# Weighting the experts' outputs behind the second product, with tokens on partitions and per-token norm factors

## The chip, the cores and the metric

The kernel is one program on one core of a Trainium2 chip. The metric is the device time of one execution in microseconds (us); smaller is better. The kernel before takes 1721.18 us, the median of three runs (1718.86 to 1728.28).

## The reference, cut to what matters

A Fourier operator of four layers turns 64 images of 64 x 64 into a field `h` of the same size; with 32 rows of text per image it gives 6144 tokens of 64 features. Two blocks follow, an attention over all tokens and a layer of eight experts with two chosen per token. The change touches these two blocks alone.

```python
h = concat([operator(x), txt], axis=1)            # 64 x 96 x 64
h = h + attn(layernorm(h))
h = h + ffn(layernorm(h))

def attn(feats):                                  # all 6144 tokens
    f = l2norm(feats.reshape(-1, 64))
    a = softmax(f @ f.T) @ f
    return l2norm(0.8 * f + 0.2 * a)

def ffn(x):                                       # W1: 8 x 64 x 128, W2: 8 x 128 x 64
    logits = x @ Wg + bg + bias
    vals, idx = top_k(logits, 2)
    combine = (one_hot(idx, 8) * softmax(vals)[..., None]).sum(1)
    hid = relu(einsum('td,edh->teh', x, W1) + b1)
    y = einsum('teh,ehd->ted', hid, W2) + b2
    return einsum('ted,te->td', y, combine)
```

## The kernel before

`operator_stage` (lines 143 to 879) computes the operator; the change does not touch it. `token_stage` (from line 880) holds `h` and the text as 48 token tiles (NT) of 128 tokens on partitions and 64 features along the free axis: `tok`. There are five engine programs, each in its own written order, and semaphores between them; no scheduler decides anything.

**Prelude.** DVE centres, scales and normalizes `tok` to `f` in two halves of 24 tiles; PE transposes `f` twice into `ft` (L1244), ACT (L1188) and DVE (L1053) copy it out. `scale_of_weights` (L1055 to L1077, with two small PE steps, L1251 and L1253) finds a power of two for splitting the expert weights into fp16 high and low parts. POOL first sets `wt32` and `wth` to zero (L987, L988).

**Attention.** 288 steps of `scores` (L1261) and `mix` (L1270), six chunks of 1024 queries by 48 key tiles, with the exponentials on ACT (L1195). Behind each chunk DVE copies the result (L1081), PE turns it (L1278), DVE copies it to `att` (L1083).

**Between attention and experts.** Whole-tensor norms on DVE in two halves of 1536 elements per partition (L1088 to L1111, squares and roots on ACT at L1179 and L1175); `z` is split into fp16 high and low (`zhl`) and transposed by PE (L1304); the gate product for all 48 tiles (L1311); the ranking of the logits for all tiles (L1120 to L1142); the transposition of the weights `cw` (L1320) with their copies and splits (L1150, L1151, L1215, L1216).

**Expert loop.** Six passes over 1024 tokens, features on partitions. For each expert PE makes the first product in fp16 (L1341: two weight parts by 512 columns, for each of two halves), broadcasts the token weights over 128 partitions (L1350), ACT applies bias and relu (L1227), DVE multiplies hidden values by weights (L1161), and PE makes the second product in fp32, both halves side by side on the array's columns (L1329), accumulating over experts in one PSUM bank. The bias `b2` enters through L1355. A pass ends with a copy (L1164), four transposes (L1363), the residual sum (L1167) and an output DMA (L979).

Of the kernel before, what the change touches and what calls it, by code (L numbers as in the profile page):

```python
# [7 lines left out]
ALU = mybir.AluOpType  # L8
# [5 lines left out]
P = 128  # L14
# [865 lines left out]
def token_stage(nc, A, h_d, out):  # L880

    with ExitStack() as ctx:
# [3 lines left out]
        def sem(name):  # L886
# [5 lines left out]
        SCALE = 256.0  # L892
        WSCALE = 1024.0
# [4 lines left out]
        z = att  # L898
        zhl = sb("zhl", [P, NT, 2, D], F16)
        ft = sb("ft", [P, NT * P])  # L900
        zx = sb("zx", [P, NT * P], F16)
        e = sb("e", [P, 4, 1024])
        ot = sb("ot", [P, 512])
        rs = sb("rsum", [P, NT, NC])
        st = sb("st", [P, 8, NT])
        idt = sb("idt", [P, P])
        idh = sb("idh", [P, P], F16)
        self32 = sb("self32", [P, E * P])
        sel = sb("sel", [P, E * P], F16)
        w1 = sb("w1", [P, E, HID])  # L910
        w1h = sb("w1h", [P, 2, E, HID], F16)
        w2 = sb("w2", [P, E, D])
        wgt = sb("wgt", [P, E])
        wgh = sb("wgh", [P, 2, E], F16)
        wscl = sb("wscl", [P, 8])
        ones = sb("ones_tok", [1, P])
        b1 = sb("b1", [P, E])
        b2 = sb("b2", [P, 2, P])
# [5 lines left out]
        wt32 = sb("wt32", [P, NT * P])  # L924
        wth = sb("wth", [P, NT * P], F16)
        wscale, wunscale = wscl[:, 5:6], wscl[:, 6:7]
        hb = e[:, 0:2, :].rearrange("p a (b n) -> p a b n", b=2)
        hw = e[:, 2:4, :].rearrange("p a (b n) -> p a b n", b=2)
        ps = ctx.enter_context(nc.psum_tensor("ps_tok", [P, 8, 512], F32))

        ld, small, chain, rooted = sem("ld"), sem("small"), sem("chain"), sem("rooted")
        sp_passed = sem("sp_passed_tok")
        to_root, root_ok = sem("to_root"), sem("root_ok")
        to_square, square_ok = sem("to_square"), sem("square_ok")
        peak_ok, row_mm, one_ok, all_mm, w1_ok = (sem(n) for n in (
            "wpeak_ok", "wrow_mm", "wone_ok", "wall_mm", "w1_ok"))
        wt_hi = sem("wt_hi")
        idh_ok, split_ok = sem("idh_ok"), sem("split_ok")
# [5 lines left out]
        zt_ok = [sem("zt_ok0"), sem("zt_ok1")]  # L944
        z_ok, zt_mm, lg_mm, cw_ok, wt_mm, wt_ok = (sem(n) for n in (
            "z_ok", "zt_mm", "lg_mm", "cw_ok", "wt_mm", "wt_ok"))
        h_mm, h_ok, wb_mm, hw_ok, y_mm, y_ok, yt_mm, o_ok, o_st = (sem(n) for n in (
            "th_mm", "th_ok", "wb_mm", "hw_ok", "ty_mm", "ty_ok", "yt_mm", "o_ok", "o_st"))
        N_LD, N_SMALL = 4, 11

        def prime(eng, *sems):

            for s in sems:
                eng.sem_inc(s, 1)
# [4 lines left out]
        def _(sp):  # L959
# [6 lines left out]
            sp.wait_ge(rooted, 1)  # L966
            for dst, src in (
                    (self32[:, :], A["table"][:, T_SEL:T_END]),
                    (w1[0:64, :, :], A["ew1"].rearrange("e c h -> c e h")),
                    (w1[64:P, :, :], A["ew1"].rearrange("e c h -> c e h")),  # L970
                    (w2[:, :, :], A["ew2"].rearrange("e h c -> h e c")),
                    (wgt[0:64, :], A["wg"]), (wgt[64:P, :], A["wg"]),
                    (b1[:, :], A["eb1"]), (b2[0:E, 0, 0:D], A["eb2"]), (b2[0:E, 1, D:], A["eb2"]),
                    (bgb[:, 0, :], A["bg"]), (bgb[:, 1, :], A["bias"])):
                sp.dma_start(dst, src).then_inc(small, 16)
            ov = out.rearrange("b (r t) d -> (b r) (t d)", r=2)
            with sp.Fori(0, NC) as q:
                wait_alone(sp, o_ok, q + 1 + 1, sp_passed)
                sp.dma_start(ov[:, bass.ds(q * 8 * D, 8 * D)], tok[:, bass.ds(q * 8, 8), :].rearrange("p t d -> p (t d)")  # L979
                             ).then_inc(o_st, 16)  # L980
            sp.wait_ge(o_st, 16 * NC)

        @block.gpsimd
        def _(pool):
            g = nc.gpsimd
            g.memset(b2[:, :, :], 0.0)
            g.memset(wt32[:, :], 0.0)  # L987
            g.memset(wth[:, :], 0.0).then_inc(rooted, 1)  # L988
# [4 lines left out]

        @block.vector
        def _(dve):
            prime(dve, ot_ok, att_ok, hw_ok, y_ok, o_ok)
# [22 lines left out]
            n_square = [0]  # L1019

            def squares(T):

                n_square[0] += 1
                dve.wait_ge(square_ok, n_square[0])
                return v.tensor_reduce(st[:, 1, T], tmp[:, T, :], AX.X, ALU.add)  # L1025

            def variance(T):

                then(squares(T))
                root(v.tensor_scalar(st[:, 2, T], st[:, 1, T], 1.0 / D, 1e-5, ALU.mult, ALU.add))  # L1030

            dve.wait_ge(ld, 16 * N_LD)
            v.tensor_copy(idh[:, :], idt[:, :]).then_inc(idh_ok, 1)
            for T in HALVES:
                center(tok, f, T)
            for T in HALVES:
                variance(T)
            for half, T in enumerate(HALVES):
# [4 lines left out]
                then(v.tensor_scalar(st[:, 4, T], st[:, 4, T], 1e-12, None, ALU.max))  # L1043
                then(v.reciprocal(st[:, 5, T], st[:, 4, T]))
                then(v.tensor_tensor(st[:, 4, T], st[:, 5, T], st[:, 3, T], ALU.mult))
                v.tensor_tensor(f[:, T, :], f[:, T, :], wide(st[:, 4, T]), ALU.mult).then_inc(split_ok, 1)
            for i in range(E):
                v.memset(order[:, i:i + 1], float(E - i))

# [45 lines left out]
            for T in HALVES:  # L1095
                root(squares(T))
# [329 lines left out]
```

## Time and profile before

| | us |
|---|---|
| median of three runs | 1721.18 |
| the profiled execution's own time | 1732.64 |
| its span, first to last instruction | 1730.8 |
| operator stage and loads | 0 to 929 |
| prelude of the token stage | 929 to 962 |
| attention | 962 to 1515 |
| norms, gate, ranking, transposes | 1515 to 1589 |
| expert loop | 1589 to 1726 |
| end | 1726 to 1731 |

The stages are read from the timeline, by the first and last instruction of the lines named above. The mean granted clock of TensorE over the span was 0.934 of full speed; the engine has two levels, 1.2 and 2.4 GHz, which a profile shows as 0.50 and 1.00. The profiled execution is 11.5 us longer than the median of the runs.

### The profile page before, as it was taken

Reading aid. Unit: us, or ns where it says so; the run is one execution under the profiler, and the core shown is the slowest. Engines: PE = TensorE matmul, PEld = TensorE weight load, DVE = VectorE, ACT = ScalarE, POOL = GpSimd, SP = SyncE. Lnnn points to the kernel's source line nnn. Section 1 sums busy time; section 2 is a strip of 40 time slices with the busy share of each in tenths; the row PEclk is TensorE's granted clock in tenths of the full one; section 3 lists DMA queues with packets and bytes.
Section 4 is the critical chain, followed back from the end, with each engine's and each line's share of the span. In section 5 each row is a group of like instructions: output and inputs, shape, how many; then the busy total and the mean of one; then the engine's idle time right before and its main releaser. Section 6 shows DMA issues by size and latency. Waiting matters only on the chain. (4 is left out here: it accounts for less than half of the span.)

```text
span 1730.8 us, 39915 instructions
## 1 busy us (share of the span) xinstructions
PE 1483.7 (86%) x17161; PEld 558.2 (32%) x17161; DVE 837.9 (48%) x903; ACT 787.1 (45%) x1115; POOL 287.6 (17%) x395
## 2 busy tenths in 40 slices
PE   3769899898999989877861999999999999915998
PEld 1524243342433434243211433333333333302332
DVE  2358887888788888765874100000000000096554
ACT  0225444453454545443441555555555555524554
POOL 3715143150523416040002000000000000000000
PEclk9979999999999999877885999999999999957999
DMA  4634646464555646543102000000000000000000
GB/s 82 172 62 126 147 132 157 103 183 103 153 140 133 172 105 178 120 134 79 25 10 75 1 1 0 1 0 1 0 1 1 1 1 1 1 0 0 13 12 12
DMA packets 108813, 113.98 MB, mean 66 GB/s; under 512 B 66452, under 2 KB 95348, under 8 KB 107368
## 3 DMA queue, kind: packets, MB, share of 16 engines
q1 hardware_dynamic: 93288, 73.76, 17.8%
q0 software_dynamic: 15360, 37.77, 8.2%
q8 instruction: 134, 2.20, 0.6%
q14 instruction: 31, 0.25, 0.1%
HBM read 75.69 MB, written 35.80 MB: 64 GB/s over the span
## 5 line engine op out<-in xcount | busy, mean ns | idle before, releaser
L1195 ACT ACTIVATE e<-ps_tok 128x1024 f32<-128x1024 f32 x288 | 292.0, 1019 | 245.5 <-PE ps_tok L1261 245.5
L432 ACT ACTIVATE r<-ps 128x2048 f32<-128x2048 f32 x128 | 240.3, 1877 | 297.9 <-PE ps L754 293.4
L553 DVE STREAM_TRANSPOSE rt<-r 128x2048 f32<-128x2048 f32 x128 | 291.4, 2278 | 4.2 <-ACT r L432 2.6
L1261 PE MATMUL ps_tok<-ft 64*128 64x512 f32 x1152 | 288.8, 620 | 0.0
L1270 PE MATMUL ps_tok<-e,f 128*64 128x512 f32 x1152 | 278.7, 605 | 0.0
L1081 DVE COPY ot<-ps_tok 128x512 f32<-128x512 f32 x6 | 4.1, 691 | 531.1 <-PE ps_tok L1270 531.1
L754 PE MATMUL ps<-field,tab 24*64 24x512 f32 x2048 | 152.7, 651 | 24.3 <-ACT r L432 19.2
L568 DVE STREAM_TRANSPOSE field<-ps 128x1024 f32<-128x1024 f32 x128 | 157.9, 1234 | 27.2 <-PE ps L743 26.3
L1261 PEld LDWEIGHTS ps_tok<-ft 64*128 64x128 f32 x1152 | 100.4, 188 | 185.2 <-ACT e L1195 111.2
L743 PE MATMUL ps<-zt,tab 48*64 48x192 f32 x2048 | 119.7, 350 | 31.2 <-DMA zt<-modes_scratch 14.7
L782 PE MATMUL ps<-rt,gsel 128*32 128x512 f32 x1024 | 137.9, 661 | 4.6 <-DVE qacc L562 3.2
L371 POOL TENSOR_SCALAR wch<-wch,tab 128x384 f32<-128x384 f32 x96 | 120.4, 1255 | 78.0 <-DMA wch<-in_fwt 57.5
L1270 PEld LDWEIGHTS ps_tok<-e,f 128*64 128x64 f32 x1152 | 69.9, 136 | 188.4 <-issue 148.1
L523 DVE STREAM_TRANSPOSE tt<-ps 128x512 f32<-128x512 f32 x192 | 123.8, 683 | 12.8 <-PE ps L629 11.1
L363 POOL DMA_DIRECT2D wch<-in_fwt x96 | 56.9, 593 | 428.6 <-PE ps L709 428.3
L629 PE MATMUL ps<-r,tab 64*32 64x512 f32 x1536 | 108.6, 606 | 14.7 <-DVE qacc L562 14.7
L743 PEld LDWEIGHTS ps<-zt,tab 48*64 48x64 f32 x2048 | 73.2, 140 | 104.3 <-issue 50.8
L395 ACT COPY zc<-ps 128x384 f32<-128x384 f32 x96 | 45.9, 478 | 128.5 <-PE ps L709 128.5
L365 POOL DMA_DIRECT2D wch<-in_fwt x192 | 100.1, 527 | 5.0 <-issue 4.7
L1227 ACT ACTIVATE e<-ps_tok,b,wscl 128x512 f32<-128x512 f32 x96 | 69.5, 773 | 68.8 <-PE ps_tok L1341 68.8
L709 PEld LDWEIGHTS ps<-spec,wch 64*64 64x64 f32 x4608 | 83.1, 137 | 53.7 <-issue 48.0
L709 PE MATMUL ps<-spec,wch 64*64 64x32 f32 x4608 | 87.8, 221 | 4.5 <-ACT r L432 2.0
(170 smaller groups left out, 1139.4 us busy)
## 6 DMA issues: line engine op xcount, KB each, us to landing
wch<-in_fwt POOLq DMA_DIRECT2D x96, 192.0 KB, 3.2
wch<-in_fwt POOLq DMA_DIRECT2D x192, 96.0 KB, 3.6
modes_scratch<-zo SPq DMA_DIRECT2D x96, 192.0 KB, 3.2
rs<-new_modes_scratch SPq DMA_DIRECT2D x72, 192.0 KB
new_modes_scratch<-rr SPq DMA_DIRECT2D x24, 432.0 KB
zt<-modes_scratch SPq DMA_DIRECT2D x16, 576.0 KB, 8.6
zt<-modes_scratch SPq DMA_DIRECT2D x16, 288.0 KB
zt<-modes_scratch SPq DMA_DIRECT2D x32, 144.0 KB
```

The lines of the kernel that those rows point to most:

```text
L371: g.tensor_scalar(cols, cols, tab[:, T_SG:T_SG + 1], None, ALU.mult).then_inc(w_neg, 1)
L432: nc.scalar.activation(r[:, n % 2, :, :], ps[:, 0:4, :], ACT.Relu).then_inc(r_ok, 1)
L523: last = v.transpose(tt[:, slot, :, j, :, :].rearrange("p b o c -> p b (o c)"), ps[:, 6 + j, :].rearrange("p (xo n x) -> p n xo x", xo=8, ...
L553: v.transpose(rt[:, n % 3, :, :], r[:, n % 2, :, :]).then_inc(rt_ok, 1)
L568: v.transpose(field[:, n % 2, :, :, :, :].rearrange("p xo j n x -> p (j n) xo x"), ps[:, 4:6, :].rearrange("p j (n c) -> p (j n) c", c=32) ...
L709: last = mm(ps[64 * h:64 * h + 64, a, HB * k:HB * k + HB], wch[rows, c % 4, 64 * ky:64 * ky + 64], spec[rows, m, half, HB * ky:HB * ky + H ...
L743: last = mm(dst[:, :, :, 12 * ri:12 * ri + 12], ea[unit % 2][ri][rows, :], src, start=True, stop=True)
L754: last = mm(ps[64 * j:64 * j + 64, q, :].rearrange("p (xo n) -> p xo n", xo=8), db[rows, :], src, start=True, stop=True)
L782: last = mm(ps[32 * w:32 * w + 32, 6, :], gsel[:, 2 * l + g, :], src, start=(g == 0), stop=(g == 1))
L1195: nc.scalar.activation(e[:, n % 4, :], ps[:, bank:bank + 2, :].rearrange("p a n -> p (a n)"), ACT.Exp, accum_out=rs[:, n % NT, n // NT:n / ...
L1261: last = mm(ps[:, bank + h, :], ft[rows, j * P:j * P + P], ft[rows, i0:i0 + 512], start=True, stop=True)
L1270: last = mm(ps[64 * h:64 * h + 64, 4, :], f[:, j, :], e[:, n % 4, 512 * h:512 * h + 512], start=(j == 0), stop=(j == NT - 1))
```

## The change

The token stage from the prelude on is rewritten; the sums stay those of the reference.

- **Norms by factors.** DVE forms, per attention chunk, the dot products f.att and att.att per token (`products`, L1094 to L1101). Behind the attention, `weights` (L1103 to L1136) works out per-token factors alone, for the first 40 tiles and later for the last 8, with two roots on ACT each time; `normalized(c)` (L1142 to L1145) then makes `zz` of one chunk of 8 tiles as alpha f + beta att. POOL adds the residual of the attention (`grow`, L1013 to L1016).
- **Chunk by chunk.** Transposition of `zz` (`turn_z`, L1372), the copy `turned` on ACT (L1237), `gate` (L1381), `ranked` (L1152 to L1167) and `combined` (L1172 to L1177) are done for one chunk at a time, from the second chunk on inside the expert loop of the chunk ahead.
- **First product in fp32.** `up(quad, pair)` (L1402): 512 tokens, two experts side by side on the array's rows (64 features each), no fp16 parts. `hidden` on ACT (L1285) is the relu.
- **Second product with tokens on partitions.** `down(quad, pair)` (L1414): the hidden values, 128 x 128, are the stationary operand, and the expert's 64 columns of weights move. One result per expert and token tile stays in PSUM. `weighted` on DVE (L1184) multiplies 1024 of them per partition by the token weights, `reduced` (L1199) sums over the eight experts, `finish` on POOL (L1021) adds to `tok`.
- The bias `b2` comes through `shift` (L1388) and `shift_out` (L1394), added by `shifted` on DVE (L1191).
- `scale_of_weights`, the broadcast L1350, the zeroing of `wt32` and `wth` and the copy `idh` are gone; the output goes out in 12 DMAs instead of 6.
- PSUM banks 0 to 3 are two slots of two banks, used in turn by `up`, `turn_z`, `gate` and `shift`: user number s waits until user s - 2 has been read out (`slot`, L1362).

```diff
+            def weights(T):
...
+                then(v.tensor_reduce(s, sums, AX.X, ALU.add))
+                then(v.reciprocal(s, s))
...
+                root(v.tensor_copy(k, q))
...
+                dve.wait_ge(root_ok, n_root[0])
...
+            def normalized(c):
...
+                v.tensor_tensor(zz[:, c % 2, :, :], f[:, T, :], wide(mixw[:, 0, T]), ALU.mult)
+                part = tmp[:, 16 + 8 * (c % 2):24 + 8 * (c % 2), :]
+                then(v.tensor_tensor(part, att[:, T, :], wide(mixw[:, 1, T]), ALU.mult))
+                v.tensor_tensor(zz[:, c % 2, :, :], zz[:, c % 2, :, :], part, ALU.add).then_inc(z_ok, 1)
+            def ranked(c):
...
+                dve.wait_ge(lg_mm, c + 1)
+                last = v.tensor_tensor(L.rearrange("p (i r) e -> p r i e", r=2),
+                                       ps[:, bank:bank + 2, 0:4 * E].rearrange("p r (i e) -> p r i e", e=E),
+                                       bgb[:, 0, :][:, None, None, :].broadcast_to([P, 2, 4, E]), ALU.add)
+                last.then_inc(slot_free[slot_g(c) % 2], 1)
...
+            def weighted(quad, half):
+                T, bank, E4 = slice(4 * quad, 4 * quad + 4), 4 + 2 * half, slice(4 * half, 4 * half + 4)
+                dve.wait_ge(y_mm, 4 * quad + 2 * half + 2)
+                v.tensor_tensor(prod[:, :, E4, :], ps[:, bank:bank + 2, :].rearrange("p a (b e d) -> p (a b) e d", b=2, e=4),
+                                cw[:, T, E4, None].broadcast_to([P, 4, 4, D]), ALU.mult).then_inc(y_free[half], 1)
+            attended(NC - 1)
+            weights(EARLY)
+            normalized(0)
+            products(NC - 1)
+            weights(LATE)
+            ranked(0)
+            combined(0)
+            for c in range(NC):
+                weighted(2 * c, 0)
+                if c + 1 < NC:
+                    normalized(c + 1)
+                shifted(c)
+                weighted(2 * c, 1)
+                reduced(2 * c)
+                weighted(2 * c + 1, 0)
+                if c + 1 < NC:
+                    ranked(c + 1)
+                weighted(2 * c + 1, 1)
+                reduced(2 * c + 1)
+                if c + 1 < NC:
+                    combined(c + 1)
...
+            def slot(s):
+                if s >= 2:
+                    pe.wait_ge(slot_free[s % 2], s // 2)
+                return 2 * (s % 2)
+            def up(quad, pair):
+                bank = slot(slot_h(quad, pair))
+                pe.wait_ge(slot_free[slot_z(quad // 2) % 2], slot_z(quad // 2) // 2 + 1)
+                for r in range(2):
+                    rows = slice(64 * r, 64 * r + 64)
+                    last = mm(ps[:, bank + r, :], w1[rows, pair, :], zt[rows, 512 * quad:512 * quad + 512], start=True, stop=True)
+                last.then_inc(h_mm, 1)
+            def down(quad, pair):
+                k, half = 4 * quad + pair, pair // 2
...
+                for r in range(2):
+                    i = 2 * (pair % 2) + r
+                    for t in range(4):
+                        c0 = 256 * (t % 2) + D * i
+                        last = mm(ps[:, 4 + 2 * half + t // 2, c0:c0 + D], hb[:, k % 2, r, P * t:P * t + P],
+                                  w2[:, 2 * pair + r, :], start=True, stop=True)
+                last.then_inc(y_mm, 1)
+            turn_z(0)
+            gate(0)
+            for c in range(NC):
+                a, b = 2 * c, 2 * c + 1
+                up(a, 0)
+                if c >= 1:
+                    down(a - 1, 3)
+                up(a, 1)
+                down(a, 0)
+                up(a, 2)
+                down(a, 1)
+                shift(c)
+                up(a, 3)
+                down(a, 2)
+                shift_out(c)
+                down(a, 3)
+                if c + 1 < NC:
+                    turn_z(c + 1)
+                up(b, 0)
+                up(b, 1)
+                down(b, 0)
+                if c + 1 < NC:
+                    gate(c + 1)
+                up(b, 2)
+                down(b, 1)
+                up(b, 3)
+                down(b, 2)
+            down(2 * NC - 1, 3)
```

PE inside the expert loop, before: one half of the first product, the two broadcasts and the second product of the expert ahead. L1347 sets an address; `x2` is the same row twice.

```order
L1341 MATMUL ps_tok<-zx,w1h 128x512 [waits th_ok]
L1341 MATMUL ps_tok<-zx,w1h 128x512
L1347 REGISTER_ALU
L1350 MATMUL ps_tok<-wth,sel 128x512 [waits hw_ok]
L1347 REGISTER_ALU
L1350 MATMUL ps_tok<-wth,sel 128x512 [waits hw_ok]
L1329 MATMUL ps_tok<-e,w2 64x512 [waits hw_ok] x2
```

The same engine in the change, in the second half of a chunk: the gate of the next chunk, `up(b, 2)`, `down(b, 1)`, `up(b, 3)`, `down(b, 2)`.

```order
L1381 MATMUL ps_tok<-wgt,ztok 128x8 [waits slot_free1,slot_free0]
L1381 MATMUL ps_tok<-wgt,ztok 128x8 x7
L1402 MATMUL ps_tok<-ztok,w1 128x512 [waits slot_free0,slot_free1]
L1402 MATMUL ps_tok<-ztok,w1 128x512
L1414 MATMUL ps_tok<-w2,hb 128x64 [waits slot_free1]
L1414 MATMUL ps_tok<-w2,hb 128x64 x7
L1402 MATMUL ps_tok<-ztok,w1 128x512 [waits slot_free0]
L1402 MATMUL ps_tok<-ztok,w1 128x512
L1414 MATMUL ps_tok<-w2,hb 128x64 [waits y_free1,slot_free1]
L1414 MATMUL ps_tok<-w2,hb 128x64 x7
```

The second product has become eight narrow products with a load each, and the third L1402 block, `up(b, 3)`, stands behind the slot that the gate has used two users earlier.

DVE inside the loop, before: one multiplication for each half and expert, behind the broadcast (`wb_mm`) and the relu (`th_ok`).

```order
L1158 REGISTER_ALU [waits wb_mm]
L1161 TENSOR_TENSOR e<-ps_tok,e 128x512 [waits th_ok]
L1158 REGISTER_ALU [waits wb_mm]
L1160 ISA [waits th_ok]
L1161 TENSOR_TENSOR e<-ps_tok,e 128x512 [waits ty_mm]
```

DVE in the change at the same place as PE above: the last `weighted` and `reduced` of the chunk's first half, `weighted(b, 0)`, and the first operations of `ranked` for the next chunk. `ty_mm` counts `down`, `lg_mm` the gate.

```order
L1184 TENSOR_TENSOR prod<-ps_tok,cw 128x4x256 [waits ty_mm]
L1199 TENSOR_REDUCE red<-prod 128x256 [waits y_free1,y_free0]
L1184 TENSOR_TENSOR prod<-ps_tok,cw 128x4x256 [waits ty_mm,red_ok]
L1152 TENSOR_TENSOR lg<-ps_tok,bgb 128x2x4x8 [waits lg_mm]
L1159 TENSOR_REDUCE top<-lg 128x8 [waits slot_free0]
```

L1152, which reads the gate's slot, has moved from one operation for all chunks ahead of the loop to a place behind a multiplication that waits for `down(b, 1)`.

## Rows read from the trace of the kernel before

**Rows 1.** First part of the page: busy time, share, instructions of TensorE.

```profile
PE 1483.7 (86%) x17161; PEld 558.2 (32%) x17161; DVE 837.9 (48%) x903; ACT 787.1 (45%) x1115; POOL 287.6 (17%) x395
```

**Rows 2.** Stretches: us, PE, PEld, DVE, ACT, POOL busy (count), granted clock, DMA share, GB/s.

```profile
1400.00:1500.00 100.00, 100.00 (x428) 31.22 (x426) 1.38 (x2) 55.09 (x104) 0.00 (x0) 1.00 0.00 1
...
1515.00:1588.80 73.80, 17.81 (x193) 11.35 (x194) 63.52 (x77) 24.10 (x38) 0.00 (x0) 0.58 0.00 0
...
1613.00:1635.80 22.80, 22.02 (x91) 7.05 (x89) 11.84 (x18) 11.57 (x16) 0.00 (x0) 1.00 0.03 12
```

**Rows 3.** Chain of waits, one loop pass: start us, us, what.

```profile
1613.34 0.98 PE ps_tok L1341 x4
...
1614.75 1.72 PE ps_tok L1355 x4
...
1617.77 1.01 PE ps_tok L1329 x4
...
1636.16 0.96 PE ps_tok L1341 x4
```

**Rows 4.** Timeline of the prelude: start us, us, engine, line, operation, [idle before <-releaser].

```profile
926.99 5.22 POOL L988 MEMSET wth<- 128x6144 f16 x1
...
929.01 3.27 DVE L1015 TENSOR_REDUCE st<-tok 128x24 f32<-128x1536 f32 x1
...
958.46 0.69 DVE L1053 COPY ft<-ps_tok 128x512 f32<-128x512 f32 x1 [1.05 <-PE ps_tok L1244]
...
962.03 4.64 PE L1261 MATMUL ps_tok<-ft 64*128 64x512 f32 x10
```

**Rows 5.** Timeline behind the attention and at the ranking.

```profile
1514.08 0.69 DVE L1083 COPY att<-ps_tok 128x512 f32<-128x512 f32 x1 [0.75 <-PE ps_tok L1278]
...
1514.88 0.45 DVE L1088 TENSOR_REDUCE st<-rsum 128x48 f32<-128x288 f32 x1
...
1570.19 0.21 DVE L1135 TENSOR_TENSOR st<-st 128x48 f32<-128x48 f32 x1
...
1570.71 0.19 DVE L1137 TENSOR_SCALAR st<-st 128x48 f32<-128x48 f32 x1 [0.31 <-ACT st L1208]
```

**Rows 6.** Groups by shape, several stretches: count, busy us, mean ns, idle before.

```profile
L1167 DVE TENSOR_TENSOR tok<-ps_tok,tok 128x512 f32 x6 | 4.2, 692 | 5.2 <-PE ps_tok L1363 5.2
...
L1101 DVE TENSOR_TENSOR att<-att,st 128x1536 f32<-128x1536 f32 x2 | 3.5, 1759 | 0.1
...
L1025 DVE TENSOR_REDUCE st<-tmp 128x24 f32<-128x1536 f32 x4 | 6.9, 1745 | 0.0
...
L1227 ACT ACTIVATE e<-ps_tok,b,wscl 128x512 f32<-128x512 f32 x96 | 69.5, 773 | 68.8 <-PE ps_tok L1341 68.8
...
L371 POOL TENSOR_SCALAR wch<-wch,tab 128x384 f32<-128x384 f32 x96 | 120.4, 1255 | 78.0 <-DMA wch<-in_fwt 57.5 <-DMA w2all<-in_pt 18.8
```

**Rows 7.** TensorE: a group by shape, a timeline row, a stretch as in rows 2.

```profile
L652 PE MATMUL ps<-q1t,r 32*128 32x4 f32 x16 | 3.6, 350 | 0.0
...
1726.72 0.66 PE L1363 MATMUL ps_tok<-idt,ot 128*128 128x128 f32 x4 [0.78 <-DVE ot L1164]
...
944.80:948.20 3.40, 3.35 (x32) 3.38 (x34) 2.84 (x14) 0.58 (x1) 0.00 (x0) 0.50 0.01 2
```

**Rows 8.** Pauses in the operator stage, timeline of PE; three stretches as in rows 2.

```profile
723.98 0.88 PE L743 MATMUL ps<-zt,tab 48*64 48x192 f32 x16 [1.37 <-DVE field L568]
...
787.36 0.92 PE L722 MATMUL ps<-zc,w1all 64*64 64x192 f32 x8 [2.04 <-ACT r L432]
...
783.50:786.90 3.40, 1.82 (x36) 0.66 (x28) 2.56 (x3) 1.78 (x2) 1.41 (x2) 1.00 0.51 164
...
790.30:793.70 3.40, 3.40 (x36) 1.13 (x32) 0.56 (x1) 1.20 (x2) 0.00 (x0) 0.50 0.44 109
...
797.20:800.60 3.40, 3.06 (x124) 2.08 (x120) 1.85 (x2) 1.04 (x3) 0.00 (x0) 1.00 0.03 5
```

**Rows 9.** Timeline at the end of the span.

```profile
1727.52 0.69 DVE L1167 TENSOR_TENSOR tok<-ps_tok,tok 128x512 f32 x1 [0.86 <-PE ps_tok L1363]
```

More of the change, by code:

```diff
@@ L1080, in _, with attended @@
+            dve.wait_ge(small, 16 * N_SMALL)
+            then(v.tensor_tensor(bgb[:, 0, :], bgb[:, 0, :], bgb[:, 1, :], ALU.add))
+            for i in range(E):
+                v.memset(order[:, i:i + 1], float(E - i))
+            def attended(ci):
+                T = slice(8 * ci, 8 * ci + 8)
                 dve.wait_ge(pv_mm, ci * NT + NT)
@@ new lines, in reduced @@
+            def reduced(quad):
+                for y in y_free:
+                    dve.wait_ge(y, quad + 1)
+                if quad >= 2:
+                    dve.wait_ge(o_ok, quad - 1)
+                last = v.tensor_reduce(red[:, quad % 2, :, :], prod[:, :, :, :].rearrange("p b e d -> p b d e"), AX.X, ALU.add)
+                last.then_inc(red_ok, 1)
+                dve.wait_ge(red_ok, quad + 1)
+            for ci in range(NC - 1):
+                attended(ci)
+                products(ci)
@@ new lines, in gate, with shift @@
+            def gate(c):
+                bank = slot(slot_g(c))
+                pe.wait_ge(slot_free[slot_z(c) % 2], slot_z(c) // 2 + 1)
+                for t in range(8):
+                    rows = slice(64 * (t % 2), 64 * (t % 2) + 64)
+                    last = mm(ps[:, bank + t % 2, E * (t // 2):E * (t // 2) + E], zt[rows, P * (8 * c + t):P * (8 * c + t) + P],
+                              wgt[rows, :], start=True, stop=True)
+                last.then_inc(lg_mm, 1)
+            def shift(c):
+                bank = slot(slot_b(c))
+                pe.wait_ge(cw_ok, c + 1)
+                nc.tensor.transpose(ps[0:64, bank, 0:P], cw[:, 8 * c:8 * c + 8, :].rearrange("p t e -> p (t e)"), idt[:, :]
+                                    ).then_inc(ct_mm, 1)
@@ new lines, in down @@
+            def down(quad, pair):
+                k, half = 4 * quad + pair, pair // 2
+                pe.wait_ge(slot_free[slot_h(quad, pair) % 2], slot_h(quad, pair) // 2 + 1)
+                if pair % 2 == 0 and quad >= 1:
+                    pe.wait_ge(y_free[half], quad)
+                for r in range(2):
+                    i = 2 * (pair % 2) + r
[4 more added lines that the diff above has]
+                last.then_inc(y_mm, 1)
```

505 lines of the change are left out of this document (226 added, 279 removed).

## The prediction

> **What bounds the kernel now.** I read the page first, then the stretches, the chain of waits, the timeline where stages meet, and groups by shape for durations. TensorE (PE) is busy for 86% of the span, the other engines for 48% or less [rows 1], but that is a mean over unlike stages [rows 2]. In the attention PE is busy for all of 100 us at the full clock; the change leaves its two products alone. Between attention and expert loop, 73.8 us, DVE is busy for 63.5 and PE for 17.8, at a granted clock of 0.58: DVE is the bound there. In the expert loop PE is busy for 22.0 of 22.8 us at 1.00, DVE and ACT for half: PE is the bound. So the change can gain up to about 70 us ahead of the loop and pays in PE time inside it.
>
> **The change, part by part.** All times below are on the profiled execution's span of 1730.8 us; at the end they go to the median by its ratio to the span, 1721.18 / 1730.8 = 0.9944.
>
> *Prelude.* Between the end of the last copy (958.46 + 0.69) and the first score at 962.03 lie 2.9 us of `scale_of_weights` [rows 4]. It goes, and a start of about 0.1 stays: 2.8 saved. The first centring sum took 3.27 us [rows 4] and the same shape 1.75 elsewhere [rows 6]; it started while POOL zeroed `wth` until 932.2 and ended with it. Without the zeroing 1.5 to 1.7 go. Together 4.5: the attention's last copy ends at 1514.08 + 0.69 - 4.5 = 1510.3 [rows 5]. The new products per chunk stand on a DVE that is busy for 1.4 us of 100 in the attention [rows 2], and cost nothing there; without that cover they would be 2.7 per chunk.
>
> *From attention to loop.* `weights(EARLY)` has a reduction and a reciprocal (0.45 each), 19 operations on 40 elements at 0.21 and two trips to ACT for roots of 0.52 (1570.19 to 1570.71) [rows 5]; some lie in the trips' shadow: 6.2. `normalized(0)` is three operations of 512: 3 x 0.69 = 2.1 [rows 6]. At 1518.6 PE turns the chunk: 32 instructions at the low clock at which it comes out of the wait, 3.4 (32 in a stretch of 3.40 us at 0.50 [rows 7]) and 0.2 for the start. The copy on ACT takes 1.2, the gate 2.2. First `up` at about 1525.7, against 1588.8 before: 63 us gained. In chunk 0 the first weighting waits for `ranked` and `combined`, some 20 small operations of 0.2 to 0.25 behind the late factors: 2.7 us more.
>
> *One chunk of the loop at 2.4 GHz.* A 512-column fp32 pass takes 0.43 us: four L1355 in 1.72 [rows 3]. `up` is two row tiles side by side, 2 x 0.43 as L1329's 1.01 shows for two column tiles, with 0.15 to 0.2 for the change of shape: 1.06. `down` is 16 loads of 128 columns with 64 columns moving behind each, a form that no row has. The nearest are L652, 16 loads with 4 moving columns in 3.6 us, 0.223 each, and four L1363 in 0.66, so at most 0.165 each at 1.00 [rows 7]. As the same load form cannot take 0.223 in the one row and less than 0.165 in the other at one clock, I read L652 as the low level and halve it: 0.112, near what L1363 leaves when its start of 0.2 is taken off. `down` is 16 x 0.112 + 0.15 = 1.94; the ends are 1.86 and 2.8 (0.107 and 0.165 each). The transposition is 32 at half of rows 7's pace and 0.15: 1.9; gate 1.1; `shift` 0.3; `shift_out` 1.06. Sum: 8 x (1.06 + 1.94) + 1.9 + 1.1 + 0.3 + 1.06 = 28.4.
>
> *New waits.* `up(b, 3)` needs the slot that the gate used. It is read out by the first operation of `ranked`, which stands on DVE behind `weighted(b, 0)`, and that waits for `down(b, 1)`, the last thing PE issued. PE waits for 0.2 (signal) + 1.22 (1024 elements, between 0.69 for 512 and 1.76 for 1536 [rows 6]) + 0.26 (small operation from PSUM) and loses 1.66 us in each chunk; behind it on PE stand `up(b, 3)`, then `down(b, 2)`. Smaller waits: 0.43 ahead of `down(b, 0)` behind the copy `turned` on ACT, 0.2 ahead of `up(b, 1)`. Per chunk 30.7, against 22.8 (1613.34 to 1636.16 [rows 3]): even at the full clock the loop loses 8 us a chunk.
>
> *Other engines per chunk.* DVE: four `weighted` 4.9, two `reduced` 4.6 (2048 elements on the slope of rows 6), three operations of `normalized` 2.1, `shifted` 0.7, ranking and weights about 4: 16.3. ACT: 16 relu of 0.77 [rows 6] and two copies: 13.5. POOL: four sums of 512, each 1.7 by its elements from L371's 1.255 for 384 with one operand [rows 6], up to twice that with two: 8 to 15, and its result is wanted half a chunk after it starts. All stay under PE's 30.7.
>
> *End.* Behind the last `down`: 0.2 + 1.22 + 2.3 + POOL 1.0 + the last DMA, 1730.8 - 1728.2 = 2.6 [rows 9]: 7.3.
>
> *Sum at the full clock.* 1525.7 + 2.7 + 6 x 30.7 - 4.7 (the last chunk has no transposition, gate and wait) + 7.3 = 1715. That is 16 under the span before.
>
> **What the clock does, and the forecast.** The pause of 1.66 us comes back in each chunk, and the trace shows what such pauses did. Of nine pauses of PE between 1.5 and 2.7 us at the full level in the operator stage, eight were followed by the low one; of some 45 shorter ones almost none. The row with 2.04 [rows 8] is one of the eight: the stretch with it stood at 1.00 with 1.82 us of PE work, in the next ones PE worked without a gap at 0.50, and 10 us after the pause it was at 1.00 again. The row with 1.37 is the longest of those around the border; no low level began ahead of the next pause there. 1.66 is on the side of the eight, nearer to the border than 2.04. Before the level rose, PE had worked without a gap for two stretches, 6.9 us [rows 8]. A `down` is a load with a narrow product behind each; the place of the loop most like those stretches is the 16 transpositions and the two `up` behind them, just ahead of the next pause, and there I take it to come back. So from each pause to there PE goes at half speed: 5 `up`, 6 `down`, `shift`, `shift_out`, one transposition. Extra: 5 x 0.96 + 6 x 1.85 + 0.15 + 0.97 + 1.8 = 18.8 us; five pauses make 94. Chunk 0 starts low as well, and its first half costs 12. 1715 + 94 + 12 = 1821, 90 us above the span before; on the median 1811. With two of five pauses without a fall it is 1783 (1773 on the median); with a way back that fails sometimes, up to 1840.
>
> **The rivals.** *A. The full clock holds* (the other side, faster). The pause is PE idle for 1.66 us in 30.7, and the row with 1.37 kept its level. It decides at the length of the pause: below about 1.4 us the trace shows no falls. Then 1715, on the median 1706, with 1697 to 1720 by the waits. The Trainium skill, "TensorE: Matmul & The Clock Gate", section "Why this matters for your kernels", warns of long idle gaps between bursts, and by it gaps as short as these would leave this result; this case's trace differs, with eight falls behind short ones [rows 8].
>
> *B. The low clock stays through the loop.* The transpositions do not bring it back. A chunk is then 8 x (1.92 + 3.78) + 3.7 + 2.0 + 0.5 + 1.9 = 53.7 and about 1.5 of waits, 55; 1525.7 + 6 x 55 - 7 + 2 + 7.3 = 1858, on the median 1848. For it: `down` takes most of PE's time. Against it: the level came back in the operator stage after 7 us of work without a gap [rows 8], and transposition and two `up` are 7.3 us of such work at 1.2 GHz.
>
> *C. Loads are not hidden.* In L1355 four 128-column loads cost nothing beside 512 columns [rows 3]. Behind 64 columns a load is longer than the work that could hide it. If product and load follow each other, each pair takes 0.165 as L1363's upper end, 0.05 more: 768 pairs, 37 us. At the full clock 1752, on the median 1743; with the forecast's falls 1870 and more. The Trainium skill, same page, section "The mechanism", says that loads overlap products in flight only where their row groups differ; L1355, on the same rows throughout, agrees with the opposite (0.43 per pass, load and all). By the page's rule this rival would hold.
>
> *D. The chain of factors, not PE, sets the loop.* If POOL's sums took three times the estimate, 25 per chunk, they would still end under 30.7; I give it no share of its own.
>
> **How the numbers follow.** Forecast (M, falls at the pauses): 63%. B: 12%. A: 19%. C at the full clock: 4%; the rest, 2%, anything else. The predicted time is M's, 1811. The range keeps M, B and C and leaves A out: 1735 to 1860; M's own is 1765 to 1835. About 0.5%, 8.6 us, is what a measurement of this kernel can tell from no change. A is faster by more than that for most of its own range and within it for the rest: faster 0.15, same 0.05. M, B, C are slower: 0.80.
>
> **What would show it.** In the changed kernel: first L1402 near 1526 (63 us gained) shows the factors; L1414 in groups of eight at 1.9 us at 1.00 and 3.8 at 0.50 shows the price of `down` (2.8 at 1.00 is C); a wait ahead of the fourth L1402 block of each second half, released by DVE L1152, of 1.5 to 1.8 us shows the slot; stretches at 0.50 behind it until the next L1372 show the forecast. 1.00 in all the loop with a chunk of 30 to 31 us is A; 0.50 throughout is B. The prediction is wrong most of all if pauses of 1.66 do not lower the clock.

## The result and the profile after

The change makes the kernel slower: 1818.28 us, the median of four runs (1801.87 to 1824.96), against 1724.73 before (four runs in all); the ratio is 1.0493, with a 95% interval of 1.0438 to 1.0549 (the two medians alone give 1.054, inside it). The profiled execution has a span of 1818.4 us. The ratios of the experiments leave out two runs that took over 1.5% longer than the shortest of their kernel (1755.6 us in the second experiment, 1759.4 in the fourth, at mean granted clocks of 0.926 and 0.922); no trace shows where their clock was low.

| us | before | after |
|---|---|---|
| prelude, first centring sum to first score | 33.0 | 27.4 |
| attention's last copy to the loop's first product | 74.0 | 21.6 |
| one steady pass over 1024 tokens | 22.8 | 47.0 |
| last product to the end of the span | 4.9 | 7.9 |

The page of the changed kernel, its line on TensorE and two rows of its 40 slices (busy share and granted clock, in tenths):

```profile
PE 1603.9 (88%) x17704; PEld 701.6 (39%) x17704; DVE 848.9 (47%) x957; ACT 766.0 (42%) x1101; POOL 314.8 (17%) x429
...
PE   3679898989989898887629999999999996999998
...
PEclk9979999999999999768859999999999996666665
```

PE is busy for 1603.9 us where it was for 1483.7 [rows 1]. The seven slices at the end are the start of the stage and the expert loop. The first of them reads 6 for busy, the others 9 (8 in the last), and all read 6 or 5 for the clock: in the loop the engine never waits for long, and works at the low level for much of the time. A pass of the loop before stood at 1.00 [rows 2].

Two stretches of one chunk (us, busy time and count of PE, PEld, DVE, ACT, POOL, granted clock, DMA share, GB/s):

```profile
1558.40:1568.50 10.10, 8.07 (x62) 5.41 (x58) 2.27 (x7) 3.69 (x6) 0.72 (x1) 1.00 0.04 14
...
1568.60:1602.60 34.00, 34.00 (x137) 25.61 (x137) 15.34 (x23) 6.80 (x12) 5.30 (x5) 0.50 0.01 4
```

At 1.2 GHz PE is busy for 34.0 of 34.0 us. The level alternates through the loop: 10.2 us at 1.00, then 37.5 at 0.50 (34.1 the first time), again and again; behind the fifth fall it does not come back in this profile.

PE's timeline in the same chunk (start, us, line, operation, [idle before <-releaser]):

```profile
1563.99 2.00 PE L1414 MATMUL ps_tok<-w,hb 128*128 128x64 f32 x16
...
1567.50 1.13 PE L1402 MATMUL ps_tok<-ztok,w 64*128 64x512 f32 x4 [1.52 <-DVE lg L1152]
...
1568.56 3.67 PE L1414 MATMUL ps_tok<-w,hb 128*128 128x64 f32 x16
...
1596.83 3.67 PE L1414 MATMUL ps_tok<-w,hb 128*128 128x64 f32 x16
...
1600.44 3.05 PE L1372 MATMUL ps_tok<-idt,zz 128*64 128x128 f32 x32
...
1603.42 2.31 PE L1402 MATMUL ps_tok<-ztok,w 64*128 64x512 f32 x8
...
1605.91 2.00 PE L1414 MATMUL ps_tok<-w,hb 128*128 128x64 f32 x16 [0.18 <-ACT hb L1285]
```

`down` (L1414) takes 2.00 us at 1.00. Then, ahead of `up(b, 3)`, the fourth L1402 block of the half, PE waits for 1.52 us for L1152 on DVE, the read of the gate's slot, and the next `down` takes 3.67. The level is back inside the transpositions (L1372 in 3.05, between 3.68 low and 1.97 high) and the two `up` behind them; `down` is at 2.00 again until the next such wait.

The start of the stage, timeline of DVE, POOL and PE:

```profile
1510.66 0.19 DVE L1125 TENSOR_TENSOR st<-st 128x40 f32<-128x40 f32 x1
...
1510.83 1.04 POOL L1013 TENSOR_TENSOR grown<-f,mixw 128x512 f32<-128x512 f32 x1 [588.75 <-DVE mixw L1123]
...
1510.89 1.04 DVE L1126 SCALAR_TENSOR_TENSOR st<-st,unit 128x40 f32<-128x40 f32 x1
...
1511.95 1.26 POOL L1014 TENSOR_TENSOR tok<-tok,grown 128x512 f32<-128x512 f32 x1
...
1511.96 1.31 DVE L1127 TENSOR_TENSOR st<-st 128x40 f32<-128x40 f32 x1
...
1522.41 3.68 PE L1372 MATMUL ps_tok<-idt,zz 128*64 128x128 f32 x32 [15.74 <-DVE zz L1145]
```

An operation of 40 elements takes 0.19 us, and the same kind 1.04 and 1.31 as soon as POOL's sums run; each of the two ends within 0.1 us of one of POOL's. PE waits 15.7 us for its first transposition.

Two groups of DVE in the loop (count, busy us, mean ns):

```profile
L1199 DVE TENSOR_REDUCE red<-prod 128x256 f32<-128x2048 f32 x12 | 43.9, 3661 | 1.1
...
L1184 DVE TENSOR_TENSOR prod<-ps_tok,cw 128x1024 f32<-128x1024 f32 x24 | 29.4, 1225 | 130.6 <-PE ps_tok L1414 130.6
```

### The profile page after: what moved, and what is told of

The parts are those of the page before. It is cut to its first block and busy times, and to the rows that moved or that the text cites. A ratio compares the mean times of both kernels' runs of the same rounds, so it can differ in the third digit from the quotient of the medians.

```text
span 1818.4 us, 40635 instructions
## 1 busy us (share of the span) xinstructions
PE 1603.9 (88%) x17704; PEld 701.6 (39%) x17704; DVE 848.9 (47%) x957; ACT 766.0 (42%) x1101; POOL 314.8 (17%) x429
## 5 line engine op out<-in xcount | busy, mean ns | idle before, releaser
L1414 PEld LDWEIGHTS ps_tok<-w,hb 128*128 128x128 f32 x768 | 151.0, 301 | 63.6 <-issue 54.8
L1414 PE MATMUL ps_tok<-w,hb 128*128 128x64 f32 x768 | 159.3, 394 | 1.7 <-ACT hb L1285 1.7
L743 PE MATMUL ps<-zt,tab 48*64 48x192 f32 x2048 | 119.9, 351 | 30.7 <-DMA zt<-modes_scratch 15.0
L363 POOL DMA_DIRECT2D wch<-in_fwt x96 | 57.0, 594 | 429.6 <-PE ps L709 429.4
L1285 ACT ACTIVATE hb<-ps_tok,b 128x512 f32<-128x512 f32 x96 | 60.3, 684 | 132.5 <-PE ps_tok L1402 132.4
L1013 POOL TENSOR_TENSOR grown<-f,mixw 128x512 f32<-128x512 f32 x6 | 6.3, 1044 | 588.9 <-DVE mixw L1123 588.8
```

The lines of the kernel that those rows point to most:

```text
L743: last = mm(dst[:, :, :, 12 * ri:12 * ri + 12], ea[unit % 2][ri][rows, :], src, start=True, stop=True)
L1414: last = mm(ps[:, 4 + 2 * half + t // 2, c0:c0 + D], hb[:, k % 2, r, P * t:P * t + P], w2[:, 2 * pair + r, :], start=True, stop=True)
```

## The experiments

Narrow products are those of `down`, 64 moving columns behind a load each; wide ones have 512. Theory P: the wait of 1.5 us ahead of `up(b, 3)`, among narrow products, lowers the clock in every chunk, and the narrow products keep it low until the transpositions. Theory D: the narrow products lower it whatever the waits. The third possibility, that a wait of this length lowers it whatever the products, needs the kernel before.

### The gate's slot read early

```diff
+                if c + 1 < NC:
+                    gate_read(c + 1)
                 weighted(2 * c + 1, 0)
                 if c + 1 < NC:
                     ranked(c + 1)
```

`gate_read` is L1152 of the changed kernel, taken out of `ranked`.

> The changed kernel with one move on DVE: the operation that reads the gate's slot (the first of the ranking) stands ahead of the multiplication of the second half's first two pairs, not behind it, so that the fourth first-product block of the half finds its slot free. Theory P (the pause of 1.5 us lowers the clock in each chunk): with the pause gone the level comes back once, near 1558 us, and stays at 1.00; 5 chunks of about 29 us follow, span about 1722, some 96 us under the changed kernel. Theory D (the narrow products of the second product let the level fall, pause or not): about 10 us at 1.00 in each chunk as before and only the pauses saved, 5 x 1.5: span 1805 to 1812.

Measured: ratio to the kernel before 1.0159 (1.0108 to 1.0209), span 1750.0. DVE's and PE's timeline, and two stretches:

```profile
1571.09 3.69 DVE L1203 TENSOR_REDUCE red<-prod 128x256 f32<-128x2048 f32 x1
...
1576.83 1.17 DVE L1181 TENSOR_TENSOR cw<-cw,lg 128x64 f32<-128x64 f32 x1
...
1578.15 0.27 PE L1395 MATMUL ps_tok<-idt,cw 128*64 128x128 f32 x1 [2.45 <-DVE cw L1181]
...
1556.10:1579.90 23.80, 20.84 (x147) 14.71 (x146) 13.93 (x25) 9.47 (x17) 5.53 (x6) 1.00 0.04 12
...
1580.00:1590.00 10.00, 10.00 (x49) 8.26 (x50) 4.56 (x6) 0.79 (x2) 0.39 (x1) 0.50 0.00 0
```

The stretch at 1.00 grows from 10.2 to 23.9 us and ends behind another wait, 2.45 us ahead of the weights' transposition: DVE's reduction of 3.69 us and the weights behind it, two of whose operations take 1.02 and 1.17 us beside POOL, are late now. Up to there six `down` follow each other at 2.00 us without a fall. D is refuted; P holds for the first wait, its total was missed because the second wait, hidden before by the slow PE, was not foreseen.

### A longer wait among wide products

```diff
+                v.tensor_tensor(tmp[:, 0:16, :], f[:, 0:16, :], f[:, 0:16, :], ALU.mult)
                 v.tensor_copy(ot[:, :], ps[:, 6, :]).then_inc(y_ok, 1)
```

> The kernel before with one more multiplication of 1024 elements on DVE (its result is used by nothing) ahead of the copy that ends each loop pass, so that PE pauses 1.9 to 2.0 us there instead of 0.78, six times, in a loop of wide products. If a pause of this length is enough whatever surrounds it, the granted clock falls to 0.50 behind each and stays so for 7 to 10 us: 6 x (1.2 + about 4) = 31 us, span about 1762. If it takes the narrow products as well, the clock stays at 1.00 and only the pauses are paid: 6 x 1.2 = 7 us, span about 1738.

Measured: ratio 1.0074 (1.0038 to 1.0110), span 1722.8. PE's timeline and the loop as one stretch:

```profile
1598.93 0.66 PE L1364 MATMUL ps_tok<-idt,ot 128*128 128x128 f32 x4 [1.92 <-DVE ot L1165]
...
1577.60:1720.90 143.30, 130.18 (x521) 41.30 (x519) 76.48 (x112) 67.97 (x94) 0.00 (x0) 1.00 0.02 9
```

PE waits 1.92 us at the end of each pass, longer than the 1.52 of the changed kernel, and the clock stays at 1.00 for 143 us. So a wait of this length alone is not enough either; the changed kernel's shorter one, among narrow products, was. The cost is the waits: 7 us expected, 12.8 by the ratio with its interval from 6.6 to 19. The profiled run is the shortest of ten; the mean granted clock of the others, 0.926 to 0.937, beside 0.931 to 0.939 in the kernel before, does not exclude falls in some of them.

### Products ahead of the first transposition

```diff
+            pe.wait_ge(small, 16 * N_SMALL)
+            for _ in range(12):
+                for h in range(2):
+                    rows = slice(64 * h, 64 * h + 64)
+                    mm(ps[:, h, :], ft[rows, 0:P], ft[rows, 0:512], start=True, stop=True)
             pe.wait_ge(att_ok, NC)
-            pe.wait_ge(small, 16 * N_SMALL)
             turn_z(0)
```

The early read of the first experiment is in it too, and the read of chunk 0's slot ahead of the late factors.

> The first experiment (early read of the gate's slot) and, besides, 24 score products whose results nobody reads in the wait of PE between attention and first transposition, about 10 us of work, and the read of chunk 0's gate slot ahead of the late factors. Theory P: PE comes into the loop at 1.00 and stays there; chunk 0 costs about 31 us instead of 44: span about 1705, 1 to 1.5% under the kernel before. Theory D: the level falls inside chunk 0 and about as often as in the changed kernel: span 1795 to 1812.

Measured: ratio 1.0122 (1.0061 to 1.0183), span 1756.9, not distinguishable from the first experiment. PE's timeline:

```profile
1508.53 10.57 PE L1429 MATMUL ps_tok<-ft 64*128 64x512 f32 x48
...
1524.35 1.97 PE L1379 MATMUL ps_tok<-idt,zz 128*64 128x128 f32 x16 [5.25 <-DVE zz L1145]
```

The added products cover 10.6 of 15.8 us; a wait of 5.25 is left, the level falls in it, and the transposition starts at the low one (16 instructions in 1.97 us). Both theories' numbers were missed: the start is low as ever, and the loop has the falls of the first experiment.

### The weights early as well

```diff
                 if c + 1 < NC:
                     ranked(c + 1)
+                    combined(c + 1)
                 weighted(2 * c + 1, 1)
                 reduced(2 * c + 1)
-                if c + 1 < NC:
-                    combined(c + 1)
```

On top of the first experiment.

> The first experiment and, besides, the token weights of the next chunk worked out on DVE ahead of the second half's last multiplication and reduction, so that the wait of 2.45 us ahead of the transposition of the weights goes as well. Theory P (a pause of PE among the narrow products lowers the clock): no pause over 0.7 us is left, the level comes back near 1556 us and stays at 1.00 for the rest: a chunk in 28.5 to 29 us, span about 1716, 34 under the first experiment. A rival R (the level cannot last longer than some 24 us among narrow products, pause or not): it falls again about 24 us after each rise, span about 1745.

Measured: ratio 0.9939 (0.9903 to 0.9975), span 1722.2. Two successive transpositions on PE, and the loop from the level's return on:

```profile
1587.33 1.97 PE L1378 MATMUL ps_tok<-idt,zz 128*64 128x128 f32 x32 [0.54 <-DVE tok L1195]
...
1616.18 1.97 PE L1378 MATMUL ps_tok<-idt,zz 128*64 128x128 f32 x32 [0.55 <-DVE tok L1195]
...
1561.20:1718.00 156.80, 149.00 (x1101) 107.74 (x1097) 106.74 (x145) 61.03 (x102) 28.91 (x27) 1.00 0.03 10
```

With no wait over 0.6 us left the level holds for 157 us, to the end of the loop, and a chunk takes 28.8 us (1587.33 to 1616.18), 18 less than in the changed kernel with the same PE work. The rival R, an end after some 24 us, is refuted.

### POOL later

```diff
                 pool.wait_ge(mix_ok, 2 if c == NC - 1 else 1)
+                pool.wait_ge(z_ok, 1)
```

> The changed kernel with one more wait on POOL: its residual sums begin when DVE has made the first chunk's normalized tokens, not when their factors are half done. If DVE's operations of 40 elements (1.04 to 1.31 us each beside POOL, 0.2 without) wait for POOL's running sums, the idle time of PE ahead of the first transposition falls from 15.7 to about 9 us, and the span by 7 to about 1811, less or more by where the clock's changes fall then. If they are slow for another reason, both stay.

Measured: ratio 1.0428 (1.0386 to 1.0471), span 1812.8. The first transposition on PE, what follows it on DVE and PE, and a stretch of the last chunk:

```profile
1521.35 3.54 PE L1373 MATMUL ps_tok<-idt,zz 128*64 128x128 f32 x32 [8.88 <-DVE zz L1146]
...
1525.64 1.23 DVE L1115 SCALAR_TENSOR_TENSOR dots<-st,dots 128x8 f32<-128x8 f32 x1
...
1534.04 2.08 PE L1403 MATMUL ps_tok<-ztok,w 64*128 64x512 f32 x4 [5.97 <-DVE lg L1153]
...
1794.30:1807.80 13.50, 10.44 (x76) 7.97 (x72) 6.50 (x4) 4.54 (x8) 0.72 (x1) 1.00 0.04 11
```

The wait falls from 15.74 to 8.88 us, by 6.9, and the operations that took 1.04 to 1.31 take 0.20: DVE's slow operations were POOL's doing. Most of the gain is lost again at once. POOL's sums now run beside the late factors, where an operation of eight elements takes 1.23 us, and PE waits for 5.97 us behind the first `up` for the read of the gate's slot. The second chunk's transposition starts 43.5 us behind the attention's last copy instead of 45.9. The span falls by 5.6, and the intervals of the two ratios overlap. What brings it down is the last chunk: with the same products on PE as in the changed kernel the level comes back there, 34.1 us after the fifth fall, and from that fall to the last product it takes 44.8 us instead of 54.2. So what POOL costs is shown by the first wait, not by the total.

### Both, and the first chunk in another order

The fourth and fifth experiment together; 20 score products ahead of the first transposition; and:

```diff
             products(NC - 1)
-            weights(LATE)
             gate_read(0)
             ranked(0)
             combined(0)
+            weights(LATE)
```

with the late roots on ACT moved behind the first half's relu.

> The early read, the early weights, POOL's later start, and for the first chunk: 20 score products whose results nobody reads in PE's wait ahead of the first transposition, the gate's slot read and the ranking ahead of the late factors, with the roots of these on ACT behind the first half's relu. Theory P: PE comes into the loop at 1.00 and keeps it: first transposition about 7 us earlier, chunk 0 in about 31 instead of 44 us: span 1695 to 1700, 1.5 to 2% under the kernel before. If the start falls low all the same, about 1708.

Measured: 1704.76 us, ratio 0.9841 (0.9791 to 0.9890), span 1705.2: faster than both kernels. PE's timeline and two stretches:

```profile
1511.62 1.97 PE L1381 MATMUL ps_tok<-idt,zz 128*64 128x128 f32 x32
...
1514.69 1.06 PE L1390 MATMUL ps_tok<-wgt,ztok 64*128 64x8 f32 x16 [1.10 <-ACT ztok L1244]
...
1516.90:1544.10 27.20, 26.84 (x115) 19.39 (x113) 18.97 (x48) 9.44 (x15) 4.86 (x5) 0.50 0.00 1
...
1544.20:1701.10 156.90, 149.08 (x1101) 107.78 (x1099) 106.72 (x145) 62.23 (x103) 28.86 (x27) 1.00 0.03 10
```

The transposition is done in 1.97 us, at the high level, but behind the gate (16 products of 8 columns) and its wait of 1.10 the clock falls all the same, for chunk 0's first half. So it is the second of the two outcomes expected, 1708, and 1705 came out. What it takes to keep the level there was not tried.

### A wait of middle length

`weighted` in two parts of 512 elements, with the read between them, on top of the fourth experiment:

```diff
+                for i in range(2):
+                    if i == 1 and half == 0 and quad % 2 == 1 and quad // 2 + 1 < NC:
+                        gate_read(quad // 2 + 1)
```

> The fourth experiment with a pause of middle length put back at the changed kernel's place: the second half's first multiplication is done in two parts of 512 elements, and the gate's slot is read between them, so that PE waits 0.2 + 0.69 + 0.1 = about 1.0 us in each chunk instead of 1.5 (changed kernel) or none (fourth experiment). If the length of the pause decides and the border is between the rows with 1.37 and 1.52, the level stays at 1.00 and only the pauses are paid: 5 x 1.0 = 5 us more than the fourth experiment, span about 1727. If any pause beyond the 0.7 seen so far lowers the clock among the narrow products, it falls in each chunk and the span is 1790 to 1815.

Measured: 1722.75 us in one run, span 1720.8. PE's timeline and three stretches:

```profile
1559.56 1.13 PE L1411 MATMUL ps_tok<-ztok,w 64*128 64x512 f32 x4 [0.98 <-DVE lg L1152]
...
1578.27 3.63 PE L1381 MATMUL ps_tok<-idt,zz 128*64 128x128 f32 x32 [0.61 <-DVE tok L1200]
...
1551.10:1578.30 27.20, 25.10 (x179) 18.14 (x175) 16.63 (x31) 10.47 (x18) 6.64 (x6) 1.00 0.03 10
...
1578.40:1581.70 3.30, 3.30 (x32) 3.12 (x32) 3.21 (x3) 0.00 (x0) 0.00 (x0) 0.50 0.00 0
...
1581.80:1639.70 57.90, 54.40 (x392) 38.76 (x390) 39.25 (x64) 23.04 (x38) 13.37 (x12) 1.00 0.03 10
```

The five waits of 0.98 us keep the level. Twice it falls elsewhere, at two of the four waits of 0.6 us that stand ahead of the transpositions (0.54 in the fourth experiment, without falls), and comes back 3.4 us later, within the transpositions that follow. That cost is too small to be seen in the span. So no single length separates what falls from what doesn't: what stands around the wait decides with it, and of four like waits of 0.6 us two were followed by a fall, for a reason that these traces do not show.

### A still longer wait among wide products

```diff
+                v.tensor_tensor(tmp[:, 0:24, :], f[:, 0:24, :], f[:, 0:24, :], ALU.mult)
+                v.tensor_tensor(tmp[:, 24:32, :], f[:, 24:32, :], f[:, 24:32, :], ALU.mult)
                 v.tensor_copy(ot[:, :], ps[:, 6, :]).then_inc(y_ok, 1)
```

> The second experiment (the kernel before with a longer pause at the end of each loop pass), now with two further multiplications on DVE of 1536 and 512 elements: the pause is 0.78 + 1.76 + 0.69 = about 3.2 us instead of 1.92. If the wide products around it only shift the border of the pause's length, the granted clock falls behind it and the passes get 3 to 5 us longer besides the pause itself: span 1745 to 1770. If wide products keep the level whatever the pause, 6 x 2.45 = 15 us are paid and the span is about 1740 to 1745, with 1.00 throughout the loop.

Measured: 1747.19 us in one run, span 1745.4, beside 1737.68 for the kernel before. One of the waits, and two stretches:

```profile
1610.87 0.66 PE L1365 MATMUL ps_tok<-idt,ot 128*128 128x128 f32 x4 [3.05 <-DVE ot L1166]
...
1612.20:1615.50 3.30, 3.30 (x7) 1.53 (x6) 1.46 (x3) 1.36 (x2) 0.00 (x0) 0.50 0.21 79
...
1615.60:1663.30 47.70, 41.59 (x169) 12.88 (x168) 26.15 (x37) 21.70 (x30) 0.00 (x0) 1.00 0.01 5
```

Behind three of the five inner waits of 3.05 us the level falls, and each time it is back after 3.4 us. Among wide products a longer wait is borne, and a fall is cheap. The 9.5 us between the two single runs say little: runs of the kernel before differ by 20.

### Wide products behind the wait

The first-product block behind the wait five times over, in the changed kernel:

```diff
-                for r in range(2):
+                for r in [0, 1] * (5 if quad % 2 and pair == 3 and quad < 2 * NC - 1 else 1):
```

> The changed kernel with its pause of 1.5 us, and the first-product block behind the pause done five times over (the same values into the same bank, 3.4 us more at 2.4 GHz, twice that at 1.2) in the five chunks that have the pause. If the price of a pause is the way back, and wide products without a gap bring the level back soon, the stretch at 0.50 behind each pause shrinks from 37.5 us to 3.4 to 10 us: a chunk in about 38 instead of 46.8, span 1775 to 1785, shorter with more work. If the level comes back only at the transpositions, whatever stands behind the pause, each chunk gets 6.9 us longer: span about 1850.

Measured: 1793.05 us in one run, span 1791.1. PE's timeline and three stretches:

```profile
1570.29 6.26 PE L1402 MATMUL ps_tok<-ztok,w 64*128 64x512 f32 x20 [1.52 <-DVE lg L1152]
...
1576.47 2.00 PE L1414 MATMUL ps_tok<-w,hb 128*128 128x64 f32 x16
...
1589.89 0.27 PE L1388 MATMUL ps_tok<-idt,cw 128*64 128x128 f32 x1 [2.45 <-DVE cw L1177]
...
1570.60:1573.90 3.30, 3.30 (x10) 1.28 (x10) 2.32 (x11) 0.00 (x0) 0.00 (x0) 0.50 0.00 0
...
1574.00:1590.90 16.90, 14.45 (x93) 9.53 (x89) 9.09 (x9) 5.42 (x10) 4.07 (x5) 1.00 0.03 9
...
1591.00:1604.60 13.60, 13.60 (x70) 11.26 (x70) 7.60 (x6) 1.69 (x3) 1.12 (x1) 0.50 0.00 1
```

With more work on PE the kernel is 27 us shorter. Behind the wait of 1.52 us the level falls as before, so wide products behind a wait do not prevent the fall; it is back after 3.4 us instead of 34 to 38, with the repeated products, and the next `down` takes 2.00. Then the second wait, 2.45 us, stands where the first experiment found it, and the level stays low until the transpositions, 13.6 us here and 17.1 once. The way back is what a fall costs. Whether it is the 64 columns of `down` or the load of 128 ahead of each product that holds the level low was not tried. That the second wait would show again was missed, hence 1791 and not 1775 to 1785.

## Why the prediction was right, point by point

**Direction, size and mechanism** held: 1811 was forecast, 1818 came out; falls at the wait that the prediction named, return at the transpositions. That the sum is so close is partly luck. On the span, 1821 forecast and 1818.4 measured, the attention ended 2.9 us earlier than forecast, the way from there to the first `up` was 6.2 longer, the loop 6.5 shorter and the end 0.6 longer.

The pauses of the operator stage [rows 8] were the right evidence, but read too simply: the length of a pause is not the border. 1.92 us among wide products keeps the level, 1.52 among narrow ones does not, 0.98 does. The row with 1.37 was also misread. In the kernel before, PE's timeline and a stretch:

```profile
724.79 1.38 PE L754 MATMUL ps<-field,tab 24*64 24x512 f32 x16
...
725.60:726.20 0.60, 0.57 (x8) 0.00 (x0) 0.60 (x2) 0.00 (x0) 0.00 (x0) 0.50 0.82 287
```

The low level began at 725.5, 1.5 us behind that pause and ahead of the next one (PE worked until 726.17). So rival A's ground, no falls below about 1.4 us, was not there.

**The price of `down`.** 2.00 us for 16 loads and products at 1.00 and 3.67 at 0.50, against 1.94 and 3.78. Halving L652 and taking L1363 as its check [rows 7] was right, though the profile gives 1.00 for the stretch with L652:

```profile
29.00:33.40 4.40, 4.40 (x26) 3.73 (x18) 4.37 (x6) 0.00 (x0) 4.12 (x4) 1.00 0.00 0
```

The clock's record begins only at 42.8 us. Its 0.223 for each load is the pace of the changed kernel at 0.50, 16 in 3.67. Load and product overlap (rival C refuted): one after the other, the rows' upper end of 0.165 gives 2.8. The Trainium skill ("TensorE: Matmul & The Clock Gate", section "The mechanism") has a line by which loads overlap only between different row groups, and a sentence that lets a load into the background weight buffer run ahead too. The line does not hold here: these loads use all rows in each, and overlap with the products, 0.121 us per pair.

**The waits.** 1.52 us for an expected 1.66, released by L1152. Ahead of `down(b, 0)` it was 0.18 to 0.51 for 0.43, behind ACT's L1285; ahead of `up(b, 1)` next to nothing for 0.2.

**The extra at the low level** was mis-sized in two terms that cancel. A chunk takes 47.0 us instead of 30.7 + 18.8 = 49.5: what the low level adds is about 17 (47.0 less the fourth experiment's 28.8, less the wait of 1.5, plus the 0.5 that stands there in its place) and not 18.8, and the rest is 0.9 shorter. And the last chunk was charged as if the level came back, though it has no transposition: in the profile it stays low to the end, 54 us from the fifth fall to the last product, some 10 us more. The fifth experiment shows that this too varies: there two `up` alone brought the level back in the last chunk.

**The front.** Between the attention's last copy and the first `up` 21.6 us instead of 15.4. The step that failed is the sum of small operations at 0.21 each: it took POOL's sums, in the part on other engines, for work that runs beside DVE without touching it. The fifth experiment gives 6.9 us for that; with POOL at rest `weights(EARLY)` takes 6.0 us there, for 6.2 in the forecast, and beside POOL 11.1 in the changed kernel. The Trainium skill ("GPSIMD Engine Reference", section "1. Specifications") says that POOL shares its way to SBUF with DVE, to the harm of DVE's instructions with two SBUF inputs or in a two-port mode; the trace agrees, and shows whole operations held until POOL's ends.

**The reduction.** 3.66 us instead of 2.3. It reads elements that stand 64 apart; the slope was taken from sums over neighbours [rows 6]. Short groups are not the reason: L1110, over six neighbours each, takes 0.39 us for 240 elements and 0.20 for 48, about 1.0 ns an element. That the distance is the reason is what is left; no run changes it alone. In the forecast's case this costs little, since the slow PE covers it. In rival A it fails the sum: with the clock held, the weights of the next chunk come 2.45 us late, so A's 1715 could not have come out; without the first wait the span is 1750, and only with both gone 1722.

**The prelude** saved 5.6 us for 4.5. Behind it the change saved 2.9 more that the prediction does not have. PE's first score products, in the kernel before and in the changed one:

```profile
962.03 6.58 PE L1261 MATMUL ps_tok<-ft 64*128 64x512 f32 x16
...
957.46 3.70 PE L1329 MATMUL ps_tok<-ft 64*128 64x512 f32 x16 [0.88 <-DVE ft L1075]
```

Before, PE waited for 2.46 us inside `scale_of_weights`, and the level was at 0.50 from 961.0 to 967.9. The change takes out that wait, and the fall with it. The prediction put the low clock behind a wait on one side only.

**Rival B** was there in part: the level returned in every chunk but the last.

**Small slips** that change nothing: the parts of `weights(EARLY)` add up to 5.9 us and not 6.2; 768 times 0.05 is 38 and not 37; B takes `up` at the low level at 1.92, where the forecast's own terms make 2.02 (measured 2.01); POOL's four sums took 4.6 us for an estimate of 8 to 15.

**Other rules.** The advice of the Trainium skill ("TensorE: Matmul & The Clock Gate", section "Why this matters for your kernels") against long idle gaps, by which A would hold, is not enough here: 1.52 us did it, five times.

## What to carry to other kernels

A wait on TensorE has two prices, its length and the time at the low clock behind it, and the second hangs on what the engine does next: in these traces 3.4 us with wide products or transpositions, 34 to 38 us with products of 64 columns that each follow a load of 128. Before a wide product is made narrow, look for every wait of the loop and move the reads that release buffers ahead of the work that doesn't need them: here two moves on DVE are worth 96 us of span. A wait that is taken out gives back both prices, as in the prelude. A stretch with PE busy all the time says nothing of its speed; read the granted clock beside it.

## What was not expected of the hardware

- Neither the narrow products alone (157 us at 1.00 in the fourth experiment) nor a wait of 1.92 us alone (143 us at 1.00 in the second) lowered the clock; a wait of 1.5 us or more among the narrow products did, in all five chunks of the changed kernel and in all four of the first experiment that had one. Shorter ones did at times: 1.10 us between transposition and gate in the sixth, 0.6 us in two cases of four in the seventh.
- Narrow products, with an `up` between every two `down` and PE busy for 34.0 of 34.0 us at 0.50, did not bring the level back; ten wide ones in a row (20 instructions) did within 3.4 us.
- Four of DVE's small operations on SBUF took 1.04 to 1.31 us instead of 0.2 and ended with POOL's. `weighted`, which reads PSUM, took 1.22 us in all 24 cases of the changed kernel, where POOL rests meanwhile, and also in the four of the first experiment that ran beside POOL's sums.
- A sum over eight elements that stand 64 apart cost 3.65 us for 2048, 1.8 ns an element, against 1.0 to 1.1 for neighbours.
